# Six vector-engine operations change places within the period of a Nystrom attention

### What does this kernel compute?

```python
x = x + 0.5 * ffn(layernorm(x))
x = x + attention(layernorm(x))
x = x + 0.5 * ffn(layernorm(x))

# attention: 8 batches of 512 tokens, 16 heads of 16, 64 landmarks
q_l = q.reshape(B, H, 64, 8, 16).mean(-2)        # landmarks of q; k_l likewise
s1 = softmax(q @ k_l.T); s2 = softmax(q_l @ k_l.T); s3 = softmax(q_l @ k.T)
# pseudo-inverse of s2: z0 = s2.T / (col * row), then 6 times
z = 0.25 * z @ (13*I - xz @ (15*I - xz @ (7*I - xz)))     # xz = s2 @ z
out = s1 @ (z @ (s3 @ v)) @ Wo + bo
```

### What was edited?

Only the order of calls in VectorE's program of the attention changes; what each computes stays. The reciprocal (`denominators`) goes behind `chain_x(b, 0)`, the shift of s2 behind `chain_x(b, 1)` in all periods, the second half of the first maxima behind `chain_x(b, 4)`, half of the later maxima behind `chain_s(b, 5)`, and `start_y` and `product_kept`, which write the first Y and product of the next chain, go ahead of a landmark sum and of `query_block`.

```diff
--- before.py
+++ after.py
@@ -934,9 +934,9 @@
                     first_rows(1)
                 if exists(nxt):
                     s3_max(nxt, 0)
+                chain_x(b, 0)
                 if exists(old):
                     denominators(old)
-                chain_x(b, 0)
                 if exists(nxt):
                     key_block(nxt)
                 if nxt == 0:
@@ -949,10 +949,8 @@
                 chain_s(b, 1)
                 if exists(far):
                     low_tokens(far, 1)
-                if nxt > 2 and exists(nxt):
-                    s2_shift(nxt)
                 chain_x(b, 1)
-                if nxt in (1, 2):
+                if nxt > 0 and exists(nxt):
                     s2_shift(nxt)
                 if exists(done):
                     add_projection(done, 0)
@@ -983,12 +981,14 @@
                     heads_norm(old)
                 if exists(nxt):
                     row_kept(nxt)
-                    s1_max(nxt, 0, (0, 1))
+                    s1_max(nxt, 0, (0,))
                 chain_x(b, 4)
                 if exists(nxt):
+                    s1_max(nxt, 0, (1,))
                     column_max(nxt)
+                chain_s(b, 5)
+                if exists(nxt):
                     s1_max(nxt, 1, (0,))
-                chain_s(b, 5)
                 if b == NG - 1:
                     denominators(b)
                 if exists(nxt):
@@ -1002,12 +1002,12 @@
                 if exists(nxt):
                     start_t(nxt)
                 chain_x(b, 5)
+                if exists(nxt):
+                    start_y(nxt)
+                    product_kept(nxt)
                 if exists(far):
                     landmarks(far, 0, 1)
                     query_block(far)
-                if exists(nxt):
-                    start_y(nxt)
-                    product_kept(nxt)
                 if exists(far):
                     landmarks(far, 1, 0)
                     landmarks(far, 1, 1)
```

### What does the profiler show before the change?

The page is one execution under the profiler, slowest core; times in us unless marked ns, Lnnn a source line. Parts: engine busy times, 40 slices in busy tenths (PEclk is TensorE's granted clock), DMA queues, the critical chain, the costliest instruction groups (busy, mean ns, idle before and its releaser), DMA issues.

```text
span 1185.3 us, 30048 instructions
## 1 busy us (share of the span) xinstructions
PE 1096.0 (92%) x11278; PEld 886.9 (75%) x11279; DVE 767.7 (65%) x1425; ACT 581.3 (49%) x937; POOL 557.4 (47%) x774
## 2 busy tenths in 40 slices
PE   8999999999998778889889898879999999999997
PEld 6788887888887556667667676658888888888886
DVE  5746557767675755867877967545446566776764
ACT  4334246666664445355355453334434246666663
POOL 5710815666665623344434522224600717666664
PEclk8999999999999788999999998779999999999999
DMA  7181143222210400000000000012440142122220
GB/s 248 72 328 63 36 181 110 69 71 65 63 57 25 131 14 2 3 3 2 3 2 3 2 3 2 2 38 107 161 178 19 60 176 67 58 67 62 70 64 18
DMA packets 39472, 80.25 MB, mean 68 GB/s; under 512 B 6452, under 2 KB 31159, under 8 KB 38336
## 3 DMA queue, kind: packets, MB, share of 16 engines
q1 hardware_dynamic: 27568, 52.94, 12.4%
q0 software_dynamic: 11232, 25.20, 6.9%
q10 hardware_dynamic: 560, 0.52, 0.1%
HBM read 57.13 MB, written 27.00 MB: 71 GB/s over the span
## 4 chain that ended last, share of the span: by engine, by line
PE 78%; DVE 12%; ACT 3%; issue 3%; POOL 3%; DMA 1%; ACTq 0%; POOLq 0%; DVEq 0%; SPq 0%
PE PS L1730 18%; PE PS L1644 14%; PE PS L1744 12%; PE PS L1660 7%; PE PS L1737 3%; PE PS L1818 3%; DVE A_NM L805 3%; PE PS L1928 2%; PE PS L1575 2%; DVE A_NM L798 2%; PE PS L1678 2%; PE PS L1828 2%; PE PS L1941 2%; PE PS L1862 1%; PE PS L1671 1%
## 5 line engine op out<-in xcount | busy, mean ns | idle before, releaser
L1730 PE MATMUL PS<-WHL,XGH 128*128 128x512 f32 x624 | 217.6, 430 | 2.1 <-DVE WHL L676 2.1
L1485 POOL TENSOR_TENSOR A_W<-A_XC,CB 128x256 f32<-128x256 f32 x96 | 68.1, 730 | 207.3 <-DVE A_XC L891 181.3
L1744 PE MATMUL PS<-WD,XNT 128*128 x624 | 149.7, 383 | 1.5 <-ACT XNT L1135 1.5
L697 DVE SCALAR_TENSOR_TENSOR XNT<-PS,SCORES,XNT 128x512 f32<-128x512 f32 x78 | 58.6, 751 | 120.4 <-PE PS L1730 120.4
L1393 POOL DMA_INDIRECT X<-xs_dram,WHO x78 | 101.2, 1297 | 70.5 <-PE PS L1678 28.2
L1730 PEld LDWEIGHTS PS<-WHL,XGH 128*128 128x128 f32 x624 | 111.4, 189 | 20.2 <-DVE WHL L676 2.6
L1130 ACT ACTIVATE XNT<-PS,SCORES 128x512 f32<-128x512 f32 x78 | 53.7, 689 | 145.9 <-PE PS L1730 145.7
L1744 PEld LDWEIGHTS PS<-WD,XNT 128*128 128x128 f32 x624 | 112.6, 190 | 15.8 <-issue 2.0
L1730 PE MATMUL PS<-WHL,XGL 128*128 128x512 f32 x312 | 123.2, 395 | 0.0
L1387 POOL TENSOR_SCALAR XNT<-WD 128x128 f32<-128x128 f32 x64 | 49.2, 787 | 119.2 <-DVE WD L570 119.2
L1660 PE MATMUL PS<-SDH,HHL 128*128 128x256 f32 x512 | 103.7, 286 | 0.5 <-DVE X L610 0.5
(11 more groups left out here) (273 smaller groups left out, 2551.9 us busy)
## 6 DMA issues: line engine op xcount, KB each, us to landing
xs_dram<-WG SPq DMA_DIRECT2D x16, 512.0 KB, 3.0
WU<-in_r_up SPq DMA_DIRECT2D x2, 4096.0 KB, 14.8
shared_dram<-X SPq DMA_DIRECT2D x16, 512.0 KB, 3.3
WG<-in_r_gate SPq DMA_DIRECT2D x2, 4096.0 KB, 19.1
WD<-in_r_down SPq DMA_DIRECT2D x4, 2048.0 KB, 7.6
X<-in_x SPq DMA_DIRECT2D x7, 512.0 KB, 9.0
X<-mid_dram SPq DMA_DIRECT2D x7, 512.0 KB, 3.8
X<-xs_dram,WHO POOLq DMA_INDIRECT x78, 2.9
```

The lines of the kernel that those rows point to most:

```text
L697: dve.scalar_tensor_tensor(B["RH"][:, u * F:(u + 1) * F], banks[3 + u][:], score(t), B["RS"][:, u * F:(u + 1) * F], ALU.mult, ALU.mult).th ...
L1485: pool.tensor_tensor(B["W"][:].rearrange("p (a m) -> p a m", m=M)[:, part, :], B["XC"][b % 2][:].rearrange("p (a w) -> p a w", w=XW)[:, pa ...
L1730: ins = pe.matmul(banks[bank][:], tok, w[:, k * F:(k + 1) * F], start=(k == 0 and i == 0), stop=(k == KD - 1 and i == 2))
L1744: ins = pe.matmul(banks[7][:, 0:D], B["HT"][:, u * F + f * P:u * F + (f + 1) * P], B["WD"][:, bass.ds(ex * (KF * D) + f * D, D)], start=(f ...
```

### How fast was the old version?

| what | value |
|---|---|
| time, median of 3 | 1190.49 us |
| time of the profiled execution | 1187.06 us |
| span in the profile | 1185.3 us |
| busy over the span: PE, DVE, ACT, POOL | 92%, 65%, 49%, 47% |
| one attention period (564.70 to 611.60 us): PE, DVE, ACT, POOL busy | 41.95, 37.31, 23.74, 20.05 of 46.90 us |
| DVE busy in 580 to 590 us | 9.96 of 10.00 us |

### What was predicted before the run?

TensorE, in order, was taken to set the attention's pace with short waits, VectorE nearly full. The terms 10 - 3.5 + 2.5 = 9 us slower gave about 1199.5 us, range 1189 to 1206.

### Faster or slower?

The edit cost 1.3% of the run time.

The changed kernel takes 1205.8 us (median of 4 runs, 1202.73 to 1208.61). Beside it the kernel before took 1189.45 us (median of 4). The ratio is 1.0131, with a 95% interval of 1.0089 to 1.0172: slower by 1.3%, or about 16 us.

The account below looks back on a forecast made before the run.

Parts of the forecast that it names:

- a late QBDR: Turn of a period: query block behind first Y and product, L1835 some 1.4 us later at seven turns, about 10 us.
- so the sum is of waits on TensorE: Attention: same arithmetic, only orders move, so the effect is the sum of TensorE's waits, 9 us slower.
- The reorder of the maxima should give nothing: VectorE's maxima: L1904 waits for the last of them and their sum is unchanged, so no gain.
- The earlier Y: Steps 0 and 1: wins back part of waits as ahead of L1928, perhaps 0.5 us in seven periods, 3.5 us.
- the 2.5 us: Gain given back: reciprocal after Y delays TensorE's second turn of tokens; late shift holds back ScalarE's exponential and V copy.
- VectorE is nearly full: Attention: VectorE has almost no idle time, while TensorE, in order, sets the pace with short waits; no size given.

Follow-up runs that it names:

- one program: The changed kernel with the reciprocal put back ahead of chain_x(b, 0), the other moves kept: 1204.17 us, ratio 1.0097 to the kernel before.

### Why was the prediction right in its direction and short in its size?

**The main cause.** The change delays the query block, which TensorE then waits for, and it gathers TensorE's idle time, behind which its clock falls. Many waits for W, 12.6 us in four middle periods, gave way to longer ones at the turn of the period, where one batch's chain ends and the next one's begins: 1.6 us for the last maxima (ahead of L1904, TensorE's first product for the new Y) and 1.5 us for QBDR (the cast of the query block, needed by L1835), and 1.4 us for the reciprocal a little later. The wait for QBDR is a direct loss. Besides, TensorE's clock fell from 2.4 to 1.2 GHz at most turns (a granted clock of 0.51 for some 7 us at the one read). The kernel went from 1189.45 to 1205.8 us. With extra matmuls in the two gaps of the turn, and VectorE's order unchanged, it took 1195.78 us; with the query block put back ahead of the first Y, and only the gap ahead of L1904 filled, 1185.25 us, where the kernel before took 1190.7 us. The filler also raised the clock where the kernel before had lost it, so these times say more than what the change took; the division is read from the periods. In four middle periods, 16.0 us longer than before, the two traces with filled gaps, where the clock stays at 1.00, divide the loss into 8.8 us of clock, 6.9 us of the query block's delay, and 0.3 us of all other moves. That filling the gaps removes the falls is shown; why one gap is followed by a fall and another, as long or longer, is not, stays open.

**The query block.** I forecast a late QBDR, with L1835 starting 1.4 us later at each of seven turns, 10 us in all. This held. The changed kernel waits for QBDR 9.8 us at seven turns, 1.4 us each. With the clock held by the filler the new order of the turn costs 1.7 us a period; 0.3 us of that is the query block itself, which takes 0.75 us in its new place and 0.45 us in the old one. With the old order put back alone the changed kernel took 1198.8 us; the new order alone took the kernel before to 1204.05 us. These are 9 us and 15 us over the kernel before, more together than the 16 us of the whole change: the parts do not add up. That either of them can bring the clock down at the same turn, and that such a fall is paid once, would explain it; no run shows it directly.

**The step that failed: "so the sum is of waits on TensorE".** The sum of waits gave 9 us, and the idle time of TensorE in the seven periods grew by 8.3 us (47.5 us of 330.9 us before, 55.8 us of 353.6 us after). That these agree is in part luck: a TensorE at the low clock waits less, and with the gaps filled the seven periods are still 12.2 us longer than before. Above all, the same instructions were busy 14.3 us longer in these periods of the slower trace, and there was no term for the clock: with the gaps filled 8.8 us of the four middle periods come back. The trace of before had a hint that such a term was possible, though not its size: the last of the seven periods, with idle times up to 2.5 us, ran at a clock of 0.83, and the four middle ones, with none over 1.6 us, at 1.00; yet the second, with one of 2.23 us, ran at 1.00 too. The forecast of 1199.5 us was low mainly for want of that term, and the measured time lies at the upper end of the range.

**The maxima.** "The reorder of the maxima should give nothing": right for its direct effect. What I overlooked is that TensorE, released sooner by the earlier Y and S, then waits for the last of them for 1.6 us in place of 0.5 us. Made alone, this reorder left the median at 1193.6 us, where the kernel before took 1190.7 us, a ratio of 1.0018 that is not clear of 1. Its profiled execution, the slowest of ten, had a clock of 0.96 in three of four periods.

**The earlier Y.** I gave it 0.5 us a period, and took 2.5 us in all back. The idle time ahead of L1928 (the product that needs W) fell by far more, from 12.6 us in four periods to 2.5 us. But the reciprocal's wait rose from 0.7 to 5.5 us and that ahead of L1904 from 1.9 to 6.3 us, and the net is the 0.3 us above. Both terms were far too small, and by luck they cancelled. With the reciprocal put back alone the kernel took 1204.2 us, no clear gain. The late shift of s2, for which part of the 2.5 us was meant, was not tried alone; it is within the 0.3 us. And "VectorE is nearly full" holds for the 10 us that were read, not for a period, in which it is busy 37.3 of 46.9 us.

**The clock.** In the changed kernel the stretches at the turn show granted clocks of 1.00 and 0.51, and the fall comes behind an idle time of 1.61 us. The Trainium skill, in "TensorE: Matmul & The Clock Gate", section "Part 1: The HAM clock gate (the "warmup" mystery)", says that a gate sets the clock by how busy TensorE has recently been, and that there are two levels, 1.2 and 2.4 GHz. The trace agrees on the two levels. The same page, section "A second HAM failure mode: psum-queue depth-cycling", tells of another kernel, one that cycles through PSUM banks, whose short idle times between groups of matmuls make the clock go up and down. The traces here agree that short idle times can do this: with those at the turn filled, the four middle periods show 1.00 in place of 0.93 to 0.95.

### What carries over to other kernels?

When an order of work is changed so that a critical chain advances sooner, look at what stood behind the work that now waits: here a cast for another engine's next instruction had 0.48 us of slack and lost it. And when short waits are traded for one long wait of the same sum, count TensorE's clock as well. What it was in stretches of the trace with idle times as long says whether a fall is possible; it gives a range and not a term, as idle times of over 2 us stood in periods with a fall and without one here. Matmuls without a use, put into such a gap, tell in one run how much of a loss is clock.

### What was not expected of the hardware?

The clock can fall after a gap of 1.6 us in a period in which TensorE is busy for 44.4 of 51.4 us, and in the changed kernel it then stayed at 1.2 GHz for about 7 us. It does not fall each time: two turns of one program, both with 1.61 us of idle time ahead of L1904, went one at 1.2 GHz (L1904 took 1.97 us) and one at 2.4 GHz (1.15 us), and in the kernel before a gap of 2.23 us passed at 2.4 GHz. Periods with a fall were about 2.6 us longer in that program, whose four runs went from 1196.74 to 1207.3 us; with the gaps filled four runs went from 1194.27 to 1197.14 us.
